# Linear attention: the parts' layout in DRAM, and the stacks read in six transfers of 48, 32 and 16 rows

## The diff under test

The parts' tensor in DRAM is laid out by segment, block, part, row within the head (16), head (8), token (512), so that one row of a stack, 8 heads of 512 tokens in bf16, is a contiguous run of 8 KB. A block's parts are written in three transfers of 128 KB, one a part, and those of the keys in reversed order, so that neighbouring parts of q and of k make pairs whose sums of indices are equal. A half's stacks are read in six transfers: for q and for k one of 48 rows, one of 32 and one of 16. The six pairs are the same as before, in another order of rows; matmuls and sizes of tiles in SBUF stay.

```diff
-PAIRS = [(0, 0), (1, 0), (0, 1), (1, 1), (2, 0), (0, 2)]
-KROWS = len(PAIRS) * HD
+ROW_SETS = (3, 2, 1)
+KROWS = sum(ROW_SETS) * HD
...
-        part_d = [nc.dram_tensor("parts_dram0", [B, 2 * KB, PARTS, P, S], BF16, kind="Internal").ap(),
+        part_d = [nc.dram_tensor("parts_dram0", [SEGS, 2 * KB, PARTS, HD, HB, T], BF16, kind="Internal").ap(),
...
+        PART_OUT = 16 * PARTS
...
-                    e.dma_start(part_d[0][b, blk, :, :, t:t + T].rearrange("c p t -> p c t"), L.parts[:, n % 3]).then_inc(signals[f"lin_part{n % 3}"], 16)
+                    for c in range(PARTS):
+                        at = c if blk < KB else PARTS - 1 - c
+                        e.dma_start(part_d[0][s, blk, at].rearrange("d h t -> h d t"), L.parts[:, n % 3, c, :]).then_inc(signals[f"lin_part{n % 3}"], 16)
...
-                    for r, (kp, qp) in enumerate(PAIRS):
-                        for stack, blk, part in ((L.q_stack, half, qp), (L.k_stack, KB + half, kp)):
-                            src = part_d[0][b, blk, part, :, t:t + T].rearrange("(h d) t -> d h t", d=HD)
-                            e.dma_start(stack[r * HD:(r + 1) * HD, half], src).then_inc(signals[f"lin_stack{half}"], 16)
+                    row = 0
+                    for n in ROW_SETS:
+                        to = slice(row, row + n * HD)
+                        row += n * HD
+                        for stack, parts in ((L.q_stack, part_d[0][s, half, 0:n]), (L.k_stack, part_d[0][s, KB + half, PARTS - n:PARTS])):
+                            e.dma_start(stack[to, half], parts.rearrange("c d h t -> (c d) h t")).then_inc(signals[f"lin_stack{half}"], 16)
```

More of the change, by code:

```diff
@@ L574, in linear_pe @@
                     pe.wait_ge("s_decayed", n - 2)
-                    pe.wait_ge(f"lin_stack{half}", 16 * 2 * len(PAIRS) * (s + 1))
+                    pe.wait_ge(f"lin_stack{half}", 16 * 2 * len(ROW_SETS) * (s + 1))
                     for j in range(HU):
@@ L650, in linear_act @@
                     e.activation(out, src, ACT.Silu).then_inc(signals["qk_silu"], 1)
-                    act.wait_ge(f"lin_part{n % 3}", 16 * (n // 3))
+                    act.wait_ge(f"lin_part{n % 3}", PART_OUT * (n // 3))
                     act.wait_ge("qk_silu", n + 1)
@@ L789, in linear_pool @@
                     pool.wait_ge("qk_mid", n + 1)
-                    pool.wait_ge(f"lin_part{n % 3}", 16 * (n // 3))
+                    pool.wait_ge(f"lin_part{n % 3}", PART_OUT * (n // 3))
                     e.tensor_tensor(L.parts[:, n % 3, 2, :], L.rest[:, n % 2, :], L.parts[:, n % 3, 1, :], ALU.subtract).then_inc(signals["qk_lo"], 1)
@@ L837, in linear_sp @@
                     n = lin.nth("qk_rest", s, blk)
-                    b, t = divmod(s * T, S)
                     sp.wait_ge("qk_lo", n + 1)
-                    e.dma_start(part_d[0][b, blk, :, :, t:t + T].rearrange("c p t -> p c t"), L.parts[:, n % 3]).then_inc(signals[f"lin_part{n % 3}"], 16)
+                    for c in range(PARTS):
+                        at = c if blk < KB else PARTS - 1 - c
+                        e.dma_start(part_d[0][s, blk, at].rearrange("d h t -> h d t"), L.parts[:, n % 3, c, :]).then_inc(signals[f"lin_part{n % 3}"], 16)
                 elif kind == "v":
@@ L847, in linear_sp @@
                     s, half = a
-                    b, t = divmod(s * T, S)
                     for blk in (half, KB + half):
                         n = lin.nth("qk", s, blk)
-                        sp.wait_ge(f"lin_part{n % 3}", 16 * (n // 3 + 1))
+                        sp.wait_ge(f"lin_part{n % 3}", PART_OUT * (n // 3 + 1))
                     if s:
                         sp.wait_ge("s_sum", lin.nth("score", s - 1, half, GRP - 1, 1) + 1)
-                    for r, (kp, qp) in enumerate(PAIRS):
-                        for stack, blk, part in ((L.q_stack, half, qp), (L.k_stack, KB + half, kp)):
-                            src = part_d[0][b, blk, part, :, t:t + T].rearrange("(h d) t -> d h t", d=HD)
-                            e.dma_start(stack[r * HD:(r + 1) * HD, half], src).then_inc(signals[f"lin_stack{half}"], 16)
+                    row = 0
[4 more added lines that the diff above has]
+                            e.dma_start(stack[to, half], parts.rearrange("c d h t -> (c d) h t")).then_inc(signals[f"lin_stack{half}"], 16)
                 elif kind == "quant":
@@ L871, in linear_over @@
             for i in range(3):
-                engine.wait_ge(f"lin_part{i}", 16 * (32 // 3 + (i < 32 % 3)))
+                engine.wait_ge(f"lin_part{i}", PART_OUT * (32 // 3 + (i < 32 % 3)))
             for half in range(KB):
-                engine.wait_ge(f"lin_stack{half}", 16 * 2 * len(PAIRS) * SEGS)
+                engine.wait_ge(f"lin_stack{half}", 16 * 2 * len(ROW_SETS) * SEGS)
         BLOCKS = SEGS * MB
```

## The computation

```python
qkvu = x @ W_qkvu.T
q, k, v, u = jnp.split(qkvu, 4, axis=-1)
q, k = _silu(to_heads(q)), _silu(to_heads(k))
...
# for every block of tokens, with a state kv carried from block to block
qkv_none_diag = einsum('bhmd,bhde->bhme', qi * q_decay, kv)
qk = einsum('bhmd,bhsd->bhms', qi, ki) * diag_decay
qkv_diag = einsum('bhms,bhse->bhme', qk, vi)
kv_new = block_decay * kv + einsum('bhsd,bhse->bhde', ki * k_decay, vi)
...
o = u * (o * rsqrt(mean(o * o) + EPS))
x = layernorm(x + o @ W_out.T)
```

## The kernel as it stood

| | |
|---|---|
| time, median of 3 | 1307.25 us |
| profiled execution: time, span | 1308.87 us, 1306.7 us |
| linear stage | from 0 to about 354 us |
| TensorE (PE) busy over the span | 1189.9 us, 91% |
| DMA in the linear stage (0 to 345 us) | 51.59 MB in 49789 packets, mean 152 GB/s |
| of these, under 2 KB | 45536 packets |
| granted TensorE clock, mean of the span | 0.973 |

### Its profile

The page is one execution under the profiler, slowest core; times in us unless marked ns, Lnnn a source line. Parts: engine busy times, 40 slices in busy tenths (PEclk is TensorE's granted clock), DMA queues, the critical chain, the costliest instruction groups (busy, mean ns, idle before and its releaser), DMA issues.

```text
span 1306.7 us, 21995 instructions
## 1 busy us (share of the span) xinstructions
PE 1189.9 (91%) x8248; PEld 558.3 (43%) x8248; DVE 716.3 (55%) x1421; ACT 907.7 (69%) x1316; POOL 433.5 (33%) x408
## 2 busy tenths in 40 slices
PE   5779989898699799899979999999999999989997
PEld 2445555555456466666621112222222222246665
DVE  2238777777769898778823112323222321276766
ACT  5223344433187787533369999999999999988984
POOL 3335465555045344356661000001000100045552
PEclk9879999999899999999989999999999999999999
DMA  9999999999110000014210111111011000000001
GB/s 269 143 130 158 138 154 157 154 127 135 26 38 1 1 2 1 4 42 136 81 52 25 41 29 41 45 33 33 26 33 33 25 25 26 1 1 18 33 34 49
DMA packets 74167, 81.62 MB, mean 62 GB/s; under 512 B 8252, under 2 KB 62268, under 8 KB 74044
## 3 DMA queue, kind: packets, MB, share of 16 engines
q1 hardware_dynamic: 74056, 80.16, 31.7%
HBM read 54.96 MB, written 25.17 MB: 61 GB/s over the span
## 4 chain that ended last, share of the span: by engine, by line
PE 31%; ACT 19%; issue 17%; POOL 5%; DVE 2%; ACTq 0%; DVEq 0%; POOLq 0%
ACT prob L1777 17%; PE psum L961 7%; POOL prob L1542 4%; PE psum L1276 4%; PE psum L1245 4%; PE psum L981 4%; PE psum L1758 3%; PE psum L1747 2%; PE psum L1719 2%; PE psum L1255 1%; PE psum L614 1%; POOL v_all L1538 1%; DVE x L396 1%; PE psum L968 1%; PE psum L946 0%
## 5 line engine op out<-in xcount | busy, mean ns | idle before, releaser
L1777 ACT ACTIVATE prob<-psum 128x1024 f32<-128x1024 f32 x512 | 472.2, 1224 | 6.4 <-PE psum L1747 3.5
L1758 PE MATMUL psum<-prob,v_all 128*32 128x512 f32 x2048 | 274.1, 607 | 0.0
L1747 PE MATMUL psum<-q_stack,k_stack 51*128 51x512 f16 x1024 | 187.7, 389 | 25.2 <-issue 3.1
L1747 PEld LDWEIGHTS psum<-q_stack,k_stack 51*128 51x128 f16 x1024 | 45.0, 93 | 295.7 <-ACT prob L1777 278.7
L1793 DVE STREAM_TRANSPOSE turned<-psum 128x512 f32<-128x512 f32 x32 | 23.0, 717 | 236.4 <-PE psum L1758 236.4
L961 PE MATMUL psum<-xT,w_first 128*128 128x512 f16 x512 | 121.4, 382 | 9.4 <-ACT gate L1002 5.1
L1171 POOL TENSOR_TENSOR total<-total,square_h 128x512 f32<-128x512 f32 x56 | 82.3, 1470 | 120.6 <-ACT square_h L1022 118.4
L549 PE MATMUL psum<-xT,w_qkvu 128*128 128x512 f32 x192 | 99.1, 645 | 9.4 <-DMA w_qkvu<-in_w_qkvu 9.4
L474 POOL TENSOR_TENSOR tq_diff<-tq_mag,tq_raw 128x512 f32<-128x512 bf16 x8 | 9.3, 1165 | 279.1 <-DVE tq_mag L461 279.1
L729 DVE TENSOR_TENSOR scored<-psum,decay 128x512 f32<-128x512 f32 x128 | 85.4, 681 | 29.2 <-PE psum L578 29.0
L1376 POOL TENSOR_TENSOR hidden<-gate 128x512 f32<-128x512 f32 x64 | 73.3, 1146 | 79.8 <-ACT gate L1297 73.5
(11 more groups left out here) (180 smaller groups left out, 2001.9 us busy)
## 6 DMA issues: line engine op xcount, KB each, us to landing
parts_dram<-parts SPq DMA_DIRECT2D x32, 384.0 KB, 3.8
q_stack<-parts_dram SPq DMA_DIRECT2D x96, 128.0 KB, 7.9
k_stack<-parts_dram SPq DMA_DIRECT2D x96, 128.0 KB, 8.6
parts_dram<-parts SPq DMA_DIRECT2D x32, 256.0 KB, 2.8
q_stack<-parts_dram SPq DMA_DIRECT2D x96, 64.0 KB, 2.1
k_stack<-parts_dram SPq DMA_DIRECT2D x96, 64.0 KB, 2.1
xT<-in_xT SPq DMA_DIRECT2D x8, 512.0 KB, 8.1
x<-in_x SPq DMA_DIRECT2D x4, 1024.0 KB, 12.1
```

The source lines that it names most:

```text
L1747: m = e.matmul(pairs[r][:, h * N:(h + 1) * N], A.k_stack[head_rows(h), s, pair, kb * P:(kb + 1) * P], A.q_stack[head_rows(h), s, pair, th ...
L1758: m = e.matmul(out_bank(n)[j * HP:(j + 1) * HP, :], v_all[:, b * TB + kb, unit * HU + j, :], A.prob[:, n % 3 * 2 + j // 2, j % 2 * N:(j % ...
L1777: e.activation(A.prob[:, buf, :], pairs[k % 3][:, :], ACT.Exp, scale=SCORE_SCALE).then_inc(signals["a_exp"], 1)
```

## Measured

About level: a run takes 0.48% less time than it did.

The changed kernel takes 1300.74 us, the median of 5 runs (1298.74 to 1302.31), against 1307.05 us before (5 runs, measured beside it). The ratio is 0.9952, with a 95% interval of 0.9941 to 0.9963: 6.3 us are gained where 14 us were forecast. The profiled execution took 1301.0 us, with a span of 1298.9 us.

What follows compares the result with a forecast made beforehand. TensorE bounds the middle despite a full DMA queue; only early stack waits shrink. 12 to 14.8 us from waits, plus 1 to 3 us clock, less 1 to 2 us issues: about 14 us less, 1293 us, range 1279 to 1302 us.

Steps and rivals of the forecast that it cites:

- The price of the writes: Before a block's stacks may be read: two more issues, 0.86 us, costing 1 to 2 us at the two exposed fetches.
- the middle of the stage would not move: Middle of the linear stage: TensorE is busy 35.6 of 40 us, so the freed DMA time stays idle behind it.
- the runs of 8 KB would speed up the reads: Stack reads: 8 KB runs instead of 1 KB pieces lift 155 to 359 GB/s, a half's fetch from 10.1 to 4.4 us.
- The size of the reads' gain: TensorE's waits for stacks near the start: some 5.7 us less each, 12 to 14.8 us together with a shorter queue.
- a higher clock after a shorter wait: Around the long wait near the start, clock 0.63: a shorter gap gives 1 to 3 us more.
- late writes as the way to the other side: Three scattered writes a block land late, ScalarE holds up each segment's projections: 28 us, about 1321 us; chance of slower 0.06.

## Afterwards

### Why the prediction was wrong in size and right in direction

**The main cause.** The changed kernel is 6.3 us faster than before (1307.05 to 1300.74 us) because two effects of about 12 us and 6 us work against each other. The stacks are read faster, since a transfer now covers 48 or 32 rows of SBUF instead of 16: with the same layout but transfers of 16 rows the kernel took 1313.14 us, 12.4 us more. The new writes of the parts are slower: with the parts written in one transfer as before, and the new reads kept, it took 1294.67 us, which is 12.25 us faster than before (1306.92 us) and 6 us faster than the change. (That run mixes the heads' rows, so its scores are of other pairs, at the same bytes and matmuls.) The price of the writes is the same with either form of the reads: the 1313.14 us lie 6.2 us above the kernel before.

**That the middle of the stage would not move: right.** From 220 to 260 us the DMA share fell from 1.00 to 0.74 at the same 155 to 157 GB/s, while TensorE stayed busy for 35.6 and 36.0 of 40 us. The gain came from the start, where TensorE waits for the first stacks of segments 0 and 1.

**That the runs of 8 KB would speed up the reads: wrong.** The prediction took the stacks' rate for a matter of short pieces, and the 359 GB/s of the inputs at the start for what long runs give. With the runs cut back to 1 KB and the six wide transfers kept, the reads went on at 185 GB/s, against 174 in the changed kernel (1302.98 us in all); with runs of 8 KB and 16 rows a transfer they fell to 100 to 127 GB/s, near the 115 GB/s before; with twelve transfers of 48, 32 and 16 rows they ran at 189 GB/s (1299.56 us). Within one fetch of the changed kernel 217 GB/s moved from 74 to 76 us, and 119 GB/s from 78 to 80 us, where by the order of the issues the sets of 16 rows are left. Only the rows that a transfer covers went with the rate. The Trainium skill, page "SBUF — State Buffer", section "Door 1: The DMA port swizzle", has DMA bandwidth depend on how many of 16 SBUF ports the partitions reach, and by its table 16 neighbouring partitions reach four ports and the sets of 48 and 32 rows used here eight each. By that page's ceiling of 435 GB/s for 16 ports, an estimate is 109 GB/s for four and 218 GB/s for eight; the trace comes near it, with 115 GB/s before for transfers of 16 rows, a little above the estimate, and 217 GB/s in the fast stretch of the changed kernel's fetch. No run here spread 16 rows over more ports, so that it is the ports and not another property of the rows is the page's word.

**The size of the reads' gain: close by luck.** Forecast were 5.7 us a fetch, from 155 to 359 GB/s. Both ends were off: where TensorE waited the rate went from 115 to 174 GB/s, and from first request to first score the two fetches took 4.2 us (15.97 to 11.80) and 3.6 us (16.58 to 13.03) less. With the writes undone the kernel gained 12.25 us in all, near the 14 us forecast, so an error in one term hid behind gains that were not counted: TensorE's stall on ScalarE in the segment between the two fetches, 2.0 us before, went away too. Of the 1 to 3 us counted for a higher clock after a shorter wait no run shows a separate piece: in the 20 us after the first score of segment 1 the mean granted clock was 0.85 before and 0.90 after, and again 0.85 with the parts written in one transfer. That 1300.74 us still lies inside the stated range of 1279 to 1302 us says little for the sum behind it.

**The price of the writes: the term that was mis-sized.** The prediction gave 1 to 2 us to two more issues a block and counted the writes' transfers as unchanged, "their pieces of 1 KB and their bytes". The measured price is about 6 us, and three writes that by the count of packets go over 16 DMA engines instead of 8 win 4 us of it back (1296.71 us, the scores again of other pairs). Their issues are shorter too, 0.433 us against 0.571, which accounts for at most 0.6 us of the 2.04 us by which the first stacks are asked for earlier. Where the last 2 us of the price come from is not settled. The new target of a write is walked head by head, 8 heads, and a walk over 128 rows brings 768 small packets more (7740 against 6972), 8 for each of 96 writes, where other transfers have 16; this points to 8 engines a write. The Trainium skill, page "DMA: Bandwidth & Descriptors", section "Why a DMA increments its semaphore by 16 and not by 1", says that a transfer is split over the largest number of engines up to 16 that divides the slowest dimension of both sides; by that rule a slowest dimension of 8 gives 8 engines, and the counts here agree. The prediction did name late writes as the way to the other side, for their issues and their scatter; it had the right place and did not look at the fan-out.

**How the late writes reach the end.** A stack may be asked for only when its blocks have landed. The first request came at 29.19 us with the new writes and at 27.14 us with the old form, and the second segment's at 68.11 and 61.91 us. Between them ScalarE waited up to 6.20 us for a part buffer that a write still held, against 3.38 us; before the change it was 6.43 us, so the faster reads had freed 3 us there and the new writes took them. The first score of segment 1 came at 81.14 and 74.63 us, a difference of 6.5 us that already covers the 6 us of the whole kernel.

### What to carry to other kernels

Look first at the SBUF rows that a transfer covers and at the slowest dimension of both its sides, and only then at the length of the contiguous run: here 16 rows a transfer gave 100 to 127 GB/s with runs of 1 KB and of 8 KB alike, and sets of 48, 32 and 16 rows together gave 174 to 189 GB/s with runs of 1, 4 and 8 KB. A layout that suits the reader can halve the writer's DMA engines, as the packet counts say it did here, so price both sides, at the place where a wait for the write lies on the path. A DMA share near 1 doesn't say that DMA sets the time: here the share fell to 0.74 at the same GB/s and the middle of the stage stayed as it was.

### What the hardware showed that was not expected

- The length of the contiguous run, from 1 KB to 8 KB, did not set the rate of the stacks' reads: 185 GB/s with pieces of 1 KB, 174 GB/s with 8 KB, and in the fast stretch of a fetch 218 and 217 GB/s.
- A transfer whose one side is walked over 8 heads first ran on 8 DMA engines, by the count of small packets (8 a transfer instead of 16), and its issue took 0.571 us against 0.433 us for the same bytes walked over 128 rows.
- Reading in pieces of 1 KB made an issue of a stack's transfer longer, about 0.61 us against 0.42 us with 8 KB, which may be why that kernel lies 2 us above the changed one; the intervals overlap.
